# Gated attention block: linear keys transposed on VectorE, keys-by-values written once and copied by ScalarE

### What does this kernel compute?

```python
qk = silu(x @ Wqk.T + bqk);  v = silu(x @ Wv.T + bv)
quad_q, lin_q, quad_k, lin_k = map(rope, four_heads(qk * gamma + beta))    # 32 wide each
quad_att = einsum('bgid,bgjd->bgij', qq, qkk) / G + bias                   # groups of 64 tokens
quad_out = einsum('bgij,bgje->bgie', relu(quad_att) ** 2, vg)
lin_kv   = einsum('bgnd,bgne->bde', lk, vg) / n                            # keys by values: 32 x 256
lin_out  = einsum('bgnd,bde->bgne', lq, lin_kv)
out = (silu(x @ Wg.T + bg) * (quad_out + lin_out)) @ Wo.T + bo
y = x + layernorm(out) + feed_forward(x)
```

### Which lines change?

VectorE transposes the linear keys straight out of the heads' bank, in 32 x 32 blocks, with four instructions; the four TensorE transposes, ScalarE's copy `kl` and the transfer from `kl` to `kb` are gone, and ScalarE writes the quadratic keys to `kb` itself. Keys by values is made once: each sequence's 256 columns are laid out as two pieces of 128 on two stripes, so that eight matmuls of 128 columns replace eight of 256. ScalarE writes rows 0 to 31 of `kvs` in four copies, then rows 32 to 63 in one copy out of SBUF; VectorE's remainder is made in four pieces. On GpSimd the power for the input's norm comes before that for the output's norm. At the start three more warming matmuls are issued, and VectorE's statistics of unit 2 come two steps later.

```diff
@@ GpSimd, per unit
+                if u + 2 < units:
+                    rstds(u + 2)
                 if u:
                     rstd3s(u - 1)
                     residuals(u)
                 if u + 2 < units:
-                    rstds(u + 2)
                     shifts(u + 2)
@@ VectorE
             def linear_keys(u):
-                dve.wait_ge(lk_done, u + 1)
+
+                dve.wait_ge(heads_done, u + 1)
                 if u:
                     dve.wait_ge(kv_done, u)
-                dve.tensor_copy(lk[:].rearrange("p t d -> p (t d)"), p_lk[:, 0:NT * QK]
-                                ).then_inc(lk_ready, 1)
+                by_token = p_heads[3 * QK:P, :].rearrange("p (t q j) -> p q t j", q=P // BLOCK, j=BLOCK)
+                for q4 in range(P // BLOCK):
+                    dve.transpose(lk[q4 * BLOCK:(q4 + 1) * BLOCK, :, :], by_token[:, q4, :, :]
+                                  ).then_inc(lk_ready, 1)
 
             def low_kv(u):
                 for b in range(NB):
-                    dve.wait_ge(kvh_ready, NB * u + b + 1)
-                    dve.scalar_tensor_tensor(out=kvs[2 * QK:3 * QK, b, :],
-                                             in0=p_kv[2 * b * QK:(2 * b + 1) * QK, 0:E],
-                                             scalar=1.0 / SEQ, in1=kvs[0:QK, b, :].bitcast(F32),
-                                             op0=ALU.mult, op1=ALU.subtract).then_inc(kv_ready, 1)
+                    for c in range(EC):
+                        at = slice((EC * b + c) * QK, (EC * b + c + 1) * QK)
+                        wide = slice(c * P, (c + 1) * P)
+                        dve.wait_ge(kvh_ready, EC * (NB * u + b) + c + 1)
+                        dve.scalar_tensor_tensor(out=kvs[2 * QK:3 * QK, b, wide], in0=p_kv[at, 0:P],
+                                                 scalar=1.0 / SEQ, in1=kvs[0:QK, b, wide].bitcast(F32),
+                                                 op0=ALU.mult, op1=ALU.subtract).then_inc(kv_ready, 1)
@@ VectorE, before the first unit and in it
             transposed_mixed()
-            stats(2)
+            linear_keys(0)
             mix(0)
...
-                    linear_keys(0)
                     low_part(1)
+                    stats(2)
                     variances(2)
@@ ScalarE
             def move_heads(n):
                 act.wait_ge(heads_done, n + 1)
-                act.wait_ge(lk_done, n)
-                act.wait_ge(k_copied, 16 * n)
-                act.activation(kl[2 * QK:P, :], p_heads[2 * QK:P, :], ACT.Identity).then_inc(heads_ready, 1)
-                act.wait_ge(lq_ready, n)
-                act.wait_ge(scores_done, n)
+                if n:
+                    act.wait_ge(scores_done, n)
+                    act.wait_ge(lq_ready, n)
+                act.activation(kb[QK:2 * QK, :], p_heads[2 * QK:3 * QK, :], ACT.Identity).then_inc(heads_ready, 1)
                 act.activation(qb[0:2 * QK, :], p_heads[0:2 * QK, :], ACT.Identity).then_inc(heads_ready, 1)
-                act.wait_ge(heads_ready, 3 * n + 1)
-                act.dma_start(kb[QK:2 * QK, :], kl[2 * QK:3 * QK, :]).then_inc(k_copied, 16)
...
             def high_kv(u):
...
                 for b in range(NB):
-                    act.activation(kvs[0:2 * QK, b, :], p_kv[2 * b * QK:2 * (b + 1) * QK, 0:E],
-                                   ACT.Identity, scale=1.0 / SEQ).then_inc(kvh_ready, 1)
+                    for c in range(EC):
+                        at = slice((EC * b + c) * QK, (EC * b + c + 1) * QK)
+                        act.activation(kvs[0:QK, b, c * P:(c + 1) * P], p_kv[at, 0:P], ACT.Identity,
+                                       scale=1.0 / SEQ).then_inc(kvh_ready, 1)
+                act.wait_ge(kvh_ready, NB * EC * (u + 1))
+                act.activation(kvs[QK:2 * QK, :, :], kvs[0:QK, :, :].bitcast(F32), ACT.Identity
+                               ).then_inc(kv_ready, 1)
@@ TensorE
-            def linear_keys(u):
-                pe.wait_ge(heads_ready, 3 * (u + 1))
-                for t in range(NT):
-                    last = pe.transpose(p_lk[:, t * QK:(t + 1) * QK], kl[3 * QK:P, tile(t)],
-                                        cst[3 * QK:P, C_ID + 3 * QK:C_ID + P])
-                last.then_inc(lk_done, 1)
...
             def keys_by_values(u):
                 pe.wait_ge(v_ready, 2 * (u + 1))
-                pe.wait_ge(lk_ready, u + 1)
+                pe.wait_ge(heads_ready, 3 * (u + 1))
+                pe.wait_ge(lk_ready, P // BLOCK * (u + 1))
+
                 for t in range(2):
                     for b in range(NB):
-                        for r in (2 * b, 2 * b + 1):
-                            last = pe.matmul(p_kv[r * QK:(r + 1) * QK, 0:E], lk[:, 2 * b + t, :],
-                                             v[:, 2 * b + t, :], start=(t == 0), stop=(t == 1))
+                        for c in range(EC):
+                            last = pe.matmul(p_kv[(EC * b + c) * QK:(EC * b + c + 1) * QK, 0:P],
+                                             lk[:, 2 * b + t, :], v[:, 2 * b + t, c * P:(c + 1) * P],
+                                             start=(t == 0), stop=(t == 1))
@@ TensorE, at the start
             pe.wait_ge(ident_loaded, 16)
+            keep_warm(1, (6,))
             transposes(0)
+            keep_warm(2, (6,))
             pe.wait_ge(w_split, 2)
```

More of the change, by code:

```diff
@@ L28 @@
 MAX_REL = 32
+KV = NB * EC + 1
 WARM = 13
@@ L118, in block_kernel @@
         kb = sb("kb", [P, UNIT])
-        kl = sb("kl", [P, UNIT])
         lk = sb("lk", [P, NT, QK])
@@ L145, in block_kernel @@
         p_att = p_v = ps[:, 0:2, :]
-        p_lk = p_kv = p_heads = ps[:, 2, :]
+        p_kv = p_heads = ps[:, 2, :]
         p_g = ps[:, 3:5, :]
@@ L165, in block_kernel @@
         q_loaded = [sem(f"q_loaded{p}") for p in range(2)]
-        k_copied, lq_copied = sem("k_copied"), sem("lq_copied")
+        lq_copied = sem("lq_copied")
         y_stored = [sem(f"y_stored{p}") for p in range(2)]
@@ L183, in block_kernel @@
         qk_done, s_ready, Z_ready = sem("qk_done"), sem("s_ready"), sem("Z_ready")
-        heads_done, lk_done = sem("heads_done"), sem("lk_done")
+        heads_done = sem("heads_done")
         heads_ready, lk_ready = sem("heads_ready"), sem("lk_ready")
@@ L691, in silu_qk @@
                                ).then_inc(s_ready, 1)
[L693 to L696, removed]
-                act.activation(kl[2 * QK:P, :], p_heads[2 * QK:P, :], ACT.Identity).then_inc(heads_ready, 1)
-                act.activation(lqs[0:QK, :], p_heads[0:QK, :], ACT.Identity).then_inc(heads_ready, 1)
             def move_heads(n):
                 act.wait_ge(heads_done, n + 1)
-                act.wait_ge(lk_done, n)
-                act.wait_ge(k_copied, 16 * n)
-                act.activation(kl[2 * QK:P, :], p_heads[2 * QK:P, :], ACT.Identity).then_inc(heads_ready, 1)
-                act.wait_ge(lq_ready, n)
-                act.wait_ge(scores_done, n)
+                if n:
+                    act.wait_ge(scores_done, n)
+                    act.wait_ge(lq_ready, n)
+                act.activation(kb[QK:2 * QK, :], p_heads[2 * QK:3 * QK, :], ACT.Identity).then_inc(heads_ready, 1)
                 act.activation(qb[0:2 * QK, :], p_heads[0:2 * QK, :], ACT.Identity).then_inc(heads_ready, 1)
-                act.wait_ge(heads_ready, 3 * n + 1)
-                act.dma_start(kb[QK:2 * QK, :], kl[2 * QK:3 * QK, :]).then_inc(k_copied, 16)
-                act.wait_ge(att_done, EC * n)
+                if n:
+                    act.wait_ge(att_done, EC * n)
                 act.activation(lqs[0:QK, :], p_heads[0:QK, :], ACT.Identity).then_inc(heads_ready, 1)
@@ L824, in _ @@
             silu_gate(0)
-            first_heads()
+            move_heads(0)
             for u in range(units):
@@ L869, in warm_up, with keep_warm @@
                 pe.wait_ge(idle_ready, 1)
-                for i in range(WARM):
-                    pe.matmul(ps[:, (0, 1, 6)[i % 3], :], idle[:],
+                keep_warm(WARM, (0, 1, 6))
+            def keep_warm(count, banks):
+                for i in range(count):
+                    pe.matmul(ps[:, banks[i % len(banks)], :], idle[:],
                               idle[:].unsqueeze(1).to_broadcast([P, NT, P]), start=True, stop=True)
@@ L927, in rotary_heads @@
                 if n:
-                    pe.wait_ge(kv_ready, NB * n)
+                    pe.wait_ge(kv_ready, KV * n)
                 else:
@@ L954, in scores @@
                     pe.wait_ge(setup_pool, 5 + NB)
[L955 to L958, removed]
+                pe.wait_ge(heads_ready, 3 * u + 2)
                 for t in range(NT):
@@ L1010, in linear @@
                 pe.wait_ge(lq_copied, 16 * (u + 1))
-                pe.wait_ge(kv_ready, NB * (u + 1))
+                pe.wait_ge(kv_ready, KV * (u + 1))
                 for c in range(EC):
@@ L1052, in _ @@
                 scores(u)
-                linear_keys(u)
```

### What does the profiler show before the change?

The page is one execution under the profiler, slowest core; times in us unless marked ns, Lnnn a source line. Parts: engine busy times, 40 slices in busy tenths (PEclk is TensorE's granted clock), DMA queues, the critical chain, the costliest instruction groups (busy, mean ns, idle before and its releaser), DMA issues.

```text
span 127.1 us, 3007 instructions
## 1 busy us (share of the span) xinstructions
PE 119.8 (94%) x963; PEld 94.7 (75%) x963; DVE 90.7 (71%) x301; ACT 94.5 (74%) x194; POOL 83.4 (66%) x101
## 2 busy tenths in 40 slices
PE   6979999999999999999999999999999999999950
PEld 2445777788689978797679868997779767986940
DVE  0677997799757974887667875797485666478573
ACT  1638798996889788877889598978887783877240
POOL 5456349964995499476976499449948736665061
PEclk9999999999999999999999999999999999999996
DMA  4964320024021602033202502030204011100202
GB/s 113 286 128 160 95 103 8 0 71 139 5 85 30 166 11 88 14 95 101 60 27 53 154 8 83 21 103 0 83 10 104 19 41 41 46 0 0 85 0 85
DMA packets 12545, 8.64 MB, mean 68 GB/s; under 512 B 2193, under 2 KB 10898, under 8 KB 12530
## 3 DMA queue, kind: packets, MB, share of 16 engines
q1 hardware_dynamic: 10672, 6.80, 18.3%
q10 hardware_dynamic: 1858, 1.66, 5.2%
HBM read 5.36 MB, written 2.11 MB: 59 GB/s over the span
## 4 chain that ended last, share of the span: by engine, by line
PE 82%; ACT 10%; issue 4%; DVE 2%; ACTq 0%; POOL 0%; DVEq 0%; POOLq 0%
PE ps L1005 11%; PE ps L1035 9%; PE ps L997 6%; PE ps L977 6%; PE ps L987 6%; PE ps L934 5%; PE ps L871 4%; PE ps L902 4%; PE ps L909 4%; PE ps L1024 4%; PE ps L906 3%; PE ps L962 3%; PE ps L907 3%; PE ps L944 3%; PE ps L1014 3%
## 5 line engine op out<-in xcount | busy, mean ns | idle before, releaser
L344 POOL TENSOR_TENSOR lqs<-qb,lqs 32x512 fp32r<-32x512 f32 x8 | 10.3, 1293 | 13.4 <-ACT lqs L711 10.5
L1005 PEld LDWEIGHTS ps<-a,v 128*128 128x128 f32 x128 | 14.9, 191 | 3.3 <-issue 3.3
L1005 PE MATMUL ps<-a,v 128*128 128x128 f32 x128 | 16.4, 281 | 0.0
L1035 PE MATMUL ps<-wo,gated 128*128 128x128 f32 x128 | 15.7, 276 | 0.1
L1035 PEld LDWEIGHTS ps<-wo,gated 128*128 128x128 f32 x128 | 14.9, 192 | 0.3 <-issue 0.3
L374 POOL TENSOR_TENSOR rstd<-var,mhalf 128x4 f32<-128x4 f32 x7 | 7.1, 1018 | 10.6 <-DVE var L548 10.6
L527 DVE TENSOR_TENSOR gated<-ps,g 128x512 f32<-128x512 f32 x14 | 9.0, 686 | 7.1 <-PE ps L1014 7.1
L367 POOL TENSOR_TENSOR rest<-ffn,xb 128x512 f32<-128x512 f32 x8 | 10.2, 1280 | 5.4 <-DVE ffn L535 4.8
L906 PE MATMUL ps<-xhi,whi 128*128 128x512 f32 x24 | 12.9, 538 | 0.7 <-issue 0.7
L741 ACT ACTIVATE v<-ps 128x512 f32<-128x512 f32 x16 | 9.4, 594 | 5.1 <-PE ps L946 4.4
L296 POOL TENSOR_TENSOR rstd<-var,mhalf 128x8 f32<-128x8 f32 x7 | 11.6, 1655 | 1.8 <-DVE var L442 1.5
(11 more groups left out here) (108 smaller groups left out, 314.7 us busy)
## 6 DMA issues: line engine op xcount, KB each, us to landing
X<-in_x SPq DMA_DIRECT2D x7, 256.0 KB, 4.5
Q<-ratio_rows SPq DMA_DIRECT2D x7, 256.0 KB, 3.4
out_y<-Y SPq DMA_DIRECT2D x7, 256.0 KB, 2.2
lqs<-lqs ACTq DMA_DIRECT2D x8, 64.0 KB, 2.0
ratio_rows<-qT SPq DMA_DIRECT2D x28, 0.5 KB
kb<-kl ACTq DMA_DIRECT2D x7, 64.0 KB, 2.0
w<-in_weights SPq DMA_DIRECT2D x1, 320.0 KB, 9.8
w<-in_weights SPq DMA_DIRECT2D x1, 288.0 KB, 3.4
```

The lines of the kernel that those rows point to most:

```text
L344: pool.tensor_tensor(lqs[QK:2 * QK, :], qb[0:QK, :], lqs[0:QK, :].bitcast(F32), ALU.subtract).then_inc(lq_ready, 1)
L1005: pe.matmul(p_att[:, c, tile(t)], v[:, t, c * P:(c + 1) * P], a2[:, t, :], start=(t == 0), stop=False, skip_group_check=True)
L1035: last = pe.matmul(bank[:, tile(t)], gated[:, c, tile(t)], wo[:, c, :], start=False, stop=(c == EC - 1), skip_group_check=True)
```

### How long did it take before?

| | |
|---|---|
| time, median of 3 runs | 129.73 us (128.78 to 129.9) |
| profiled execution | 129.74 us, span 127.1 us |
| granted TensorE clock, mean | 0.992 |
| busy: TensorE | 119.8 us (94%) |
| busy: ScalarE | 94.5 us (74%) |
| busy: VectorE | 90.7 us (71%) |
| busy: GpSimd | 83.4 us (66%) |
| chain that ended last | PE 82%, ACT 10%, issue 4%, DVE 2% |

### What did the forecast say?

TensorE set the time before; after the change it would follow ScalarE's loop. Six units saving 2.4 us together, the last about 0.6 and the first nothing took 3.0 us off 129.7: 126.7 us, between 124.6 and 129.2.

### Faster or slower?

The edit cost 0.7% of the run time.

The changed kernel takes 129.85 us (median of 20 runs, 129.3 to 130.66), the kernel before 129.31 us (20 runs, 128.15 to 131.08); the ratio is 1.007, 95% interval 1.0043 to 1.0098: slightly slower. Ratios here use undisturbed runs alone, so they need not be the quotient of the medians.

What follows compares the result with a forecast made beforehand.

Steps and rivals of the forecast that it cites:

- The step that failed: On VectorE, four transposes replace one copy; about 0.9 us more was claimed to fit into its waits.
- ScalarE's loop, forecast at 13.4 us: ScalarE's steady unit: 13.81 + 0.85 - 0.48 - 0.36 - 0.33 - 0.1, about 13.4 us; TensorE follows, saving 0.4 us a unit.
- where 0.85 was forecast: ScalarE's keys-by-values copies: two of 0.78 us become four narrow and one wide, 4 x 0.25 + 0.6, about 0.85 us more.
- TensorE's saving: TensorE's chain loses four key transposes, 0.36 us, and keys by values falls from 1.00 to about 0.65 us, saving 0.35.
- the 13.1 forecast: TensorE alone would need 13.1 us a unit after the change, instead of 13.82.
- The first unit, counted as zero: On ScalarE the first unit loses a head copy of 0.6 us and gains 0.85 us: counted as nothing.
- The last unit, forecast at 0.6 us less: In the last unit ScalarE has less to do, so about 0.6 us is saved.
- What was forecast for six units: Six steady units, each 0.4 us shorter, give 2.4 us.
- The way to the other side that was named: Narrow ScalarE copies at 0.38 us each make its loop 13.9 us; with the longer first unit the kernel ends at 130.2 us.
- The three warming matmuls, counted as zero: The warming matmuls added at the kernel's start were expected to change the time by zero.

### Why was the prediction wrong?

The forecast was 126.7 us, 3.0 us faster; measured was a ratio of 1.007, some 0.9 us slower. **The main cause: the four transposes that the change gives to VectorE stand between its feed-forward step and the low part of the input, which the next query projection waits for.** In the changed kernel TensorE waits 0.54 us for that low part in every steady unit, and the unit takes 13.92 us instead of 13.81. With three of the four transposes left out it takes 13.53 us, and the ratio falls from 1.007 to 0.9893: some 2.3 of the 3.9 us between forecast and result. Most of the rest is the first unit (0.95 us longer) and the last (0.6 us forecast, nothing gained).

VectorE's waits in the kernel before, from the timeline of one unit (start us, us, engine, line, operands, [idle before, releaser]):

```profile
72.45 0.28 DVE L510 COPY lk<-ps 128x128 f32<-128x128 f32 x1
73.50 0.69 DVE L482 TENSOR_TENSOR xlo<-ps,xhi 128x512 fp32r<-128x512 f32 x1 [0.77 <-ACT xhi L684]
...
76.76 0.87 DVE L516 SCALAR_TENSOR_TENSOR kvs<-ps,kvs 32x256 fp32r<-32x256 f32 x2 [0.92 <-ACT kvs L776]
...
78.64 1.29 DVE L527 TENSOR_TENSOR gated<-ps,g 128x512 f32<-128x512 f32 x2 [1.01 <-PE ps L1014]
...
82.02 0.69 DVE L535 SCALAR_TENSOR_TENSOR ffn<-rt,ps 128x512 f32<-128x512 f32 x1 [0.68 <-PE ps L1024]
```

- **The step that failed: "VectorE's four transposes for one copy, about 0.9 us more, fit into its waits."** They took 1.38 us for a copy of 0.28, so 1.1 more. Most of VectorE's waits were not in that stretch: the 0.92, 1.01 and 0.68 us lie outside it, and the 0.77 us before the low part (`xlo`) was for ScalarE's high part, which the change itself brought forward by 0.36: about 0.4 us of room for 1.1 us more. An engine at 71% busy was taken for one with room. Moved in front of the feed-forward step, the same transposes left a steady unit of 13.54 us. The Trainium skill (VectorE: DVE Perf Modes, Rules for kernel authors) calls VectorE's transpose the fastest for 32 x 32 within a bank; for these sixteen blocks the trace does not agree, with 1.38 us on VectorE against 0.36 us on TensorE and 0.28 us of copying.
- **The transposes were not alone in that stretch.** The variance step in it took 0.57 instead of 0.26 us beside a GpSimd addition. With ScalarE's wide copy made in the first unit alone it took 0.21 us and the unit 13.48 us, the transposes staying where they were; the whole kernel gained less than by the transposes (ratio 0.9983).
- **ScalarE's loop, forecast at 13.4 us, was nearly right.** With the transposes eased it set 13.53 us, with waits of only 0.54 and 0.19 us in its list. The mis-sized term is the copies: 1.83 us from their start to the next operation instead of 0.69, so 1.14 more, where 0.85 was forecast. Keys by values made once, without the transposes on VectorE, gave 13.99 us a unit and a ratio of 1.0128: this half of the change is slower than the kernel before.
- **TensorE's saving was real and useless.** The transposes (0.36 us) are gone and keys by values fell from 1.00 to 0.57 us, 0.08 better than forecast. With the transposes moved and ScalarE's wide copy left out a unit took 13.28 us, of which 0.23 is the linear matmuls' wait for the last piece of keys by values: without it 13.05, as the 13.1 forecast said. The change moved the limit to the two engines that took over the work.
- **The first unit, counted as zero, lost 0.95 us** (14.64 to 15.59). With keys by values made once alone it was 15.38, with the transposes alone 14.59 us: ScalarE runs without a wait from 20.53 to 30.2 us in that unit of the changed kernel, so most of what its added copies take is added to the unit. The head copy that the change drops does not make up for it: ScalarE waits 0.16, 0.52 and 0.29 us for TensorE earlier in the unit instead, where the kernel before waited only 0.35 us, before its copies.
- **The last unit, forecast at 0.6 us less, stayed as it was** (14.15 and 14.13 us). By its chain of waits it goes over VectorE there: transposes to 116.97, output steps of 2.03 us, the four remainders, and only then TensorE's linear part. No run tested that unit alone. The seventh unit gained 0.8 us. In its timeline VectorE has no statistics left in that stretch and ScalarE no normalisation; that this is the reason was not tested. What was forecast for six units came true for one.
- **The way to the other side that was named (ScalarE's narrow copies at 0.38 us each) did not happen:** four took 1.15 us together. The loss came from an engine that the prediction had put aside in half a sentence.
- **The pieces counted as zero or left out of the sum.** With GpSimd's old order the changed kernel took 130.23 us, so the order was neutral in it. But it matters as soon as the transposes stand early: 14.15 us a unit with the old order, 13.45 with the new one. The three warming matmuls, counted as zero, were not: without them the changed kernel took 130.12 us, and in 4 of 12 executions the clock fell and the time was 131.07 us. Of 92 executions of the kernel before, 41 had a mean granted clock of 0.98 or less and took 130.04 us in the median, the other 51 took 128.88 us. Against these 51 the changed kernel, which kept its clock in all 20 executions, is 1.0 us slower.
- **A version that wins:** keys by values twice as before, the transposes in front of the feed-forward step, GpSimd's new order and the first residual's addition at the start: 128.22 us, a ratio of 0.9923 (0.9873 to 0.9973) to the kernel before.

### What carries over to other kernels?

Before work is moved to an engine with idle time, find where in its list the waits are and what its next result releases: a wait on the other side of the operation that another engine waits for absorbs nothing. When one engine's saving is small against a unit, work out the loop of every other engine in the same unit too, and the loops that change engines on the way; here four of them lay between 13.1 and 13.9 us. The same instructions at another place in the list were worth 0.4 us a unit, and an order that did nothing in one arrangement was worth 0.7 in another.

### What did the hardware show?

Some of VectorE's operations that work on SBUF alone were held while GpSimd ran an elementwise operation of 512 columns. In the changed kernel the variance step, four columns, takes 0.57 us beside GpSimd's addition and 0.21 where that addition ends earlier; the mixing step takes 0.71 us alone and 2.54 beside two GpSimd operations; the four output steps take 1.13 or up to 2.80 us. Others were not held: the four remainders, with an input in PSUM, took 1.25 us beside GpSimd's `Z`, and the four aggregations (`mv`), with one input in SBUF, took 0.38 us inside the addition as elsewhere. Moving one GpSimd addition away took the second mixing step of unit 1 from 1.75 to 0.74 us and that unit from 15.36 to 14.27. The Trainium skill (SBUF — State Buffer, Who interferes with whom) gives the rule: a VectorE instruction with two SBUF inputs, or in a two-port mode, and a GpSimd instruction share a port pair, and the later one waits for the whole of the other. The trace agrees for the additions and products. It does not agree for GpSimd's power of eight columns: in the timeline of the kernel after (same columns as above) VectorE's variance step for the output, of the form that the addition held, runs inside it at its usual 0.17 us.

```profile
73.03 1.65 POOL L296 TENSOR_TENSOR rstd<-var,mhalf 128x8 f32<-128x8 f32 x1 [0.17 <-DVE var L443]
...
74.26 0.17 DVE L554 TENSOR_SCALAR var<-mv 128x4 f32<-128x4 f32 x1
```

TensorE's granted clock fell to 0.50, the lower of its two levels (1.2 GHz), in the first projection of three of the profiled executions, all of kernels without the added warming matmuls; TensorE had waited 0.73 us after the transposes of the input. In the kernel before it had waited as long and kept 1.00, so the wait alone does not decide it; in the changed kernel the wait was 0.30 us. Over the changed kernel and those of the experiments 33 of 66 executions without the added matmuls had a mean granted clock below 0.99, and 2 of 70 with them.
